# Attention and eight routed experts: two head groups' sums in one bank, lower copies first, places on GpSimd

## The diff under test

There are three parts. (1) The values of a head lie 25 columns apart in `va`, with 16 columns of zeros between; a matmul takes a window of 25 columns, with the zeros behind the values for an even group and ahead of them for an odd one, so two groups add up in one bank, in different rows. The copy to `av`, the transposition and the division are done once for two groups. (2) The rows of the experts lie in DRAM in falling order, and of a token's two copies the one for the expert of lower number is copy 0; expert 0 then has only copies 0. Of the last batch copies 0 are dispatched first, with a semaphore of their own, and expert 0's load waits for those and for all earlier batches; the load of expert 1 waits for the rest. Expert 0's first layer is issued in one piece. (3) For batches 0 to 5 ScalarE copies the ranks out of PSUM and GpSimd works out the places (`work_out_places`), in group 0 of the batch three later; dispatches stand in groups 1, 2 and 3, and for batch 5 five of eight in the group after the last head group and three in the one behind it. For all batches GpSimd works out the gates (`gates`, in place of `destinations`). The tiles `y` are the tiles `q`.

```diff
 SMALL = [
     (0, 0, "qv", "act", 1, 1), (0, 2, "logit", "dve", -2, 0), (0, 4, "avT", "dve", 0, 0), (0, 6, "oT", "act", -1, 0),
-    (1, 0, "out", "dve", -1, 0), (1, 2, "zT", "act", 2, 0), (1, 4, "avT", "dve", 0, 0), (1, 6, "qv", "act", 2, 0),
+    (1, 0, "out", "dve", -1, 0), (1, 2, "zT", "act", 2, 0), (1, 6, "qv", "act", 2, 0),
     (2, 0, "yT", "act", -1, 0), (2, 2, "hid", "act", -1, 0), (2, 4, "avT", "dve", 0, 0), (2, 6, "hid", "act", -1, 1),
-    (3, 0, "hid", "act", -1, 2), (3, 2, "hid", "act", -1, 3), (3, 4, "avT", "dve", 0, 0), (3, 4, "rank", "dve", -2, 0),
+    (3, 0, "hid", "act", -1, 2), (3, 2, "hid", "act", -1, 3), (3, 4, "rank", "act", -2, 0),
     (3, 6, "logT", "act", -1, 0),
 ]
 SMALL_APART = [
-    (1, 6, "rank", "dve", -2, 0), (3, 4, "zT", "act", 2, 0), (3, 6, "qv", "act", 2, 0),
+    (1, 6, "rank", "dve", -2, 0), (3, 4, "rank", "dve", -2, 0), (3, 4, "zT", "act", 2, 0), (3, 6, "qv", "act", 2, 0),
 ]
 ROUTE = {(0, 3): (2, 3), (0, 5): (4, 5), (0, 6): (6,), (0, 7): (7,),
          (2, 0): (8,), (2, 1): (9,), (2, 2): (10,), (2, 3): (11,), (2, 5): (12,), (2, 6): (13,),
-         (3, 0): (14,), (3, 1): (15,), (3, 5): (17, 18), (3, 6): (19, 20), (3, 7): (21,)}
+         (3, 0): (14,), (3, 1): (15,), (3, 2): (16,), (3, 5): (17, 18), (3, 6): (19, 20), (3, 7): (21,)}
...
+def pieces(b, g):
+    if b == NB:
+        table = {0: [(3, range(0, 5))], 1: [(3, range(5, 8))]}
+    elif b == NB + 1:
+        table = {0: [(3, range(0, 8))]}
+    else:
+        table = {1: [(3, range(0, 2))], 2: [(3, range(2, 5))], 3: [(3, range(5, 8))]}
+    return [(behind, rows) for behind, rows in table.get(g, []) if b - behind >= 0]
...
-            i = G - 1 if name == "avT" else b + ahead
-            if live(i, NG if name == "avT" else NB) and not apart(name, i, part):
+            i = G // 2 - 1 if name == "avT" else b + ahead
+            if live(i, NG // 2 if name == "avT" else NB) and not apart(name, i, part):
                 uses.append((name, reader, i, part))
     for at_g, at_j, name, reader, ahead, part in SMALL_APART:
-        if (at_g, at_j) == (g, j) and apart(name, b + ahead, part):
+        last_but_one = (name, at_g) == ("rank", 1)
+        if (at_g, at_j) == (g, j) and apart(name, b + ahead, part) and (name != "rank" or last_but_one == (b == NB)):
             uses.append((name, reader, b + ahead, part))
...
-        va = [sb(f"va{i}", [P, TT, NH, D + 1]) for i in range(3)]
+        va = [sb(f"va{i}", [P, TT, 16 + NH * VSTEP]) for i in range(3)]
...
-        y = [sb(f"y{i}", [P, TT, C]) for i in range(2)]
+        y = q
...
-                sp.dma_start(rec_l[r][:, :, :], rec_v[e]).then_inc(rl_in[r], 16)
+                sp.dma_start(rec_l[r][:, :, :], rec_v[NE - 1 - e]).then_inc(rl_in[r], 16)
...
+            def rows_in(i, done):
+                batches = (NB - 1 - i) // RECS + 1
+                return 16 * 2 * TT * batches - (16 * TT * (1 if done else 2) if (NB - 1) % RECS == i else 0)
             for i in range(RECS):
-                sp.wait_ge(rec_out[i], 16 * 2 * TT * ((NB - 1 - i) // RECS + 1))
+                sp.wait_ge(rec_out[i], rows_in(i, False))
+            sp.wait_ge(lower_out, 16 * TT)
             rows(0, 0)
+            sp.wait_ge(rec_out[(NB - 1) % RECS], rows_in((NB - 1) % RECS, True))
             rows(1, 1)
...
             def values(G, st):
+                n, b = G % 2, G // GB
                 if st == 0:
-                    need(pe, av_out, G)
+                    if n == 0:
+                        need(pe, av_out, G // 2)
                     pe.wait_ge(act_read, act_turn("qv", G // GB, 1))
                 pe.wait_ge(act_read, act_turn("exp", G, HG * st + HG - 1))
                 for h in range(HG):
-                    mm = pe.matmul(acc[32 * h:32 * h + D + 1, :], va[G // GB % 3][:, st, HG * (G % GB) + h, :],
-                                   probs[:, st, h, :], start=(st == 0), stop=(st == TT - 1))
+                    at = VSTEP * (HG * (G % GB) + h) + 16 * (1 - n)
+                    mm = pe.matmul(acc[32 * h:32 * h + VSTEP, :], va[b % 3][:, st, at:at + VSTEP], probs[:, st, h, :],
+                                   start=(n == 0 and st == 0), stop=(n == 1 and st == TT - 1))
                 mm.then_inc(av_part, 1)
...
             rows_T(0, 0)
-            first(0, 0, (0, 1))
+            first(0, 0, range(HC))
             rows_T(1, 1)
-            first(0, 0, (2, 3))
...
+                elif name == "rank":
+                    dst, src = ranks_s[:, :], src[:, 0:(TT + 1) * NE]
+                    need(act, route_done, i)
...
-                    if j == 1 and live(G - 1, NG):
+                    if j == 1 and G % 2 == 0 and live(G - 1, NG):
                         act.wait_ge(av_part, TT * G)
-                        need(act, dve_full, dve_turn("avT", G - 2))
+                        need(act, dve_full, dve_turn("avT", G // 2 - 2))
                         act.activation(av[:, :], acc, ACT.Copy).then_inc(av_out, 1)
...
-            def read_heads(G):
-                b, g = G // GB, G % GB
-                t4 = dve_bank("avT", G).rearrange("p (t h c) -> p t h c", t=TT, h=HG)
-                need(v, dve_read, dve_turn("avT", G - 1))
-                v.wait_ge(dve_full, dve_turn("avT", G))
-                v.reciprocal(inv_sum[:, :, :, :], t4[:, :, :, D:D + 1]).then_inc(inv_q, 1)
-                v.wait_ge(inv_q, G + 1)
-                if g == 0:
+            def read_heads(n):
+                b, part = n // 2, n % 2
+                t4 = dve_bank("avT", n).rearrange("p (t h q c) -> p t q h c", t=TT, h=HG, q=2)
+                need(v, dve_read, dve_turn("avT", n - 1))
+                v.wait_ge(dve_full, dve_turn("avT", n))
+                v.reciprocal(inv_sum[:, :, :, :].rearrange("p t (q h) c -> p t q (h c)", q=2), t4[:, :, :, :, D])\
+                    .then_inc(inv_q, 1)
+                v.wait_ge(inv_q, n + 1)
+                if part == 0:
                     need(v, act_full, act_turn("oT", b - 1))
-                v.tensor_tensor(o_tok[:, :, HG * g:HG * g + HG, :], t4[:, :, :, 0:D],
-                                inv_sum[:, :, :, :].broadcast_to([P, TT, HG, D]), ALU.mult).then_inc(dve_read, 1)
+                for q in range(2):
+                    at = 2 * HG * part + HG * q
+                    ins = v.tensor_tensor(o_tok[:, :, at:at + HG, :], t4[:, :, q, :, 0:D],
+                                          inv_sum[:, :, HG * q:HG * q + HG, :].broadcast_to([P, TT, HG, D]), ALU.mult)
+                ins.then_inc(dve_read, 1)
...
+                elif h == 12:
+                    last()
+                    need(v, route_done, i)
+                    v.tensor_tensor(pick_s[:, 0, :, :], pick[:, 0, :, :], pick[:, 1, :, :], ALU.max)
+                    step(v.tensor_tensor(pick_s[:, 1, :, :], pick[:, 0, :, :], pick[:, 1, :, :], ALU.min))
+                    last()
+                    for k in range(2):
+                        ins = v.tensor_tensor(chosen[:, k, :, :], falling[:, :, :].broadcast_to([P, TT, NE]),
+                                              pick_s[:, k, :, :].broadcast_to([P, TT, NE]), ALU.is_equal)
+                    step(ins)
...
                 elif h == 14:
                     v.wait_ge(egap_done, i + 1)
+                    need(v, gates_done, i)
                     step(v.tensor_scalar(den[:, :], e_gap[:, :], 1.0, None, ALU.add))
                 elif h == 15:
                     last()
-                    step(v.reciprocal(den[:, :], den[:, :]))
+                    v.reciprocal(den[:, :], den[:, :]).then_inc(den_done, 1)
                 elif h == 16:
                     last()
-                    need(v, rec_out[i % RECS], 16 * 2 * TT * (i // RECS))
-                    step(v.tensor_copy(rec[i % RECS][:, :, 0, C], den[:, :]))
-                    step(v.tensor_tensor(rec[i % RECS][:, :, 1, C], e_gap[:, :], den[:, :], ALU.mult))
+                    v.wait_ge(route_done, i)
...
-                        route(i, h)
+                        if h < 16 or h > 16 and i == NB - 1 or i == NB - 2:
+                            route(i, h)
...
+            def gates(k):
                 pool.wait_ge(mask_done, k + 1)
+                pool.tensor_tensor(share[:, 0, :], pick[:, 0, :, 0], pick[:, 1, :, 0], ALU.subtract)
+                pool.tensor_tensor(share[:, 1, :], pick[:, 1, :, 0], pick[:, 0, :, 0], ALU.subtract)\
+                    .then_inc(gates_q, 1)
+                pool.wait_ge(gates_q, 5 * k + 1)
+                pool.tensor_scalar(other[:, :, :], share[:, :, :], 0.0, 1.0, ALU.is_lt, ALU.mult).then_inc(gates_q, 1)
+                pool.tensor_scalar(share[:, :, :], share[:, :, :], 0.0, 1.0, ALU.is_gt, ALU.mult).then_inc(gates_q, 1)
+                pool.wait_ge(gates_q, 5 * k + 3)
+                pool.wait_ge(egap_done, k + 1)
+                pool.tensor_tensor(other[:, :, :], other[:, :, :],
+                                   e_gap[:, :].rearrange("p (a t) -> p a t", a=1).broadcast_to([P, 2, TT]), ALU.mult)\
```

(132 more changed lines are left out.)

## The program it belongs to

```python
def attention(x):                      # x: 8 x 512 x 128, 16 heads of 8; called on layernorm(x)
    x_h = x.reshape(b, t, h, d).transpose(0, 2, 1, 3)
    xw = jnp.einsum('bhtd,hde->bhte', x_h, w_att_val)
    att = softmax(jnp.einsum('bhte,bhse->bhts', xw, x_h) / jnp.sqrt(d), axis=-1)
    vx = (x @ wv_w.T + wv_b).reshape(b, t, h, d).transpose(0, 2, 1, 3)
    o = jnp.einsum('bhts,bhsd->bhtd', att, vx).transpose(0, 2, 1, 3).reshape(b, t, e)
    return o @ out_w.T + out_b

def ffn(x):                            # N = 4096 tokens, E = 8 experts, K = 2, CAP = 512, H = 512
    logits = relu(x @ rw1 + rb1) @ rw2 + rb2
    vals, ids = top_k(logits, K)
    probs_f, ids_f = softmax(vals).reshape(N * K), ids.reshape(N * K)
    m = one_hot(ids_f, E)
    pos_tok = take_along_axis(cumsum(m, axis=0) - 1, ids_f[:, None], axis=1)[:, 0]
    keep, pos_c = pos_tok < CAP, clip(pos_tok, 0, CAP - 1)
    disp = zeros((E, CAP, C)).at[ids_f, pos_c].add(repeat(x.reshape(N, C), K, axis=0) * keep[:, None])
    h = relu(einsum('enc,ech->enh', disp, ew1) + eb1[:, None, :])
    eo = einsum('enh,ehc->enc', h, ew2) + eb2[:, None, :]
    return (eo[ids_f, pos_c] * (probs_f * keep)[:, None]).reshape(Bx, Tx, K, C).sum(axis=2)

x = x + attention(layernorm(x))
x = x + ffn(layernorm(x))
```

## Baseline

| | before |
|---|---|
| time, median of 3 runs (range) | 561.48 us (559.53 to 562.16) |
| profiled execution: own time, span | 559.02 us, 557.3 us |
| busy in the span: TensorE, VectorE, ScalarE, GpSimd | 483.8, 424.6, 350.2, 312.0 us |
| 200 to 300 us: TensorE, VectorE, ScalarE, GpSimd | 99.84, 94.22, 84.37, 69.73 us of 100 |
| 430 to 460 us: TensorE, VectorE, ScalarE, GpSimd | 10.66, 9.88, 4.15, 20.34 us of 30, clock 0.69 |
| 460 to 500 us: TensorE, VectorE, ScalarE, GpSimd | 29.10, 11.11, 8.38, 14.54 us of 40, clock 0.81 |

### Profiler output for the unedited kernel

How to read it: one execution, slowest core, us unless ns; L and a number is a source line. 1 busy time by engine, 2 the same in 40 slices (tenths; PEclk the granted TensorE clock), 3 DMA queues, 4 the chain that set the end, 5 groups by cost and what they waited for, 6 DMA issues and landing times.

```text
span 557.3 us, 9764 instructions
## 1 busy us (share of the span) xinstructions
PE 483.8 (87%) x3039; PEld 171.2 (31%) x3039; DVE 424.6 (76%) x1023; ACT 350.2 (63%) x676; POOL 312.0 (56%) x677
## 2 busy tenths in 40 slices
PE   4699999999999999999999999999997601999920
PEld 2132222223322322332232233222223201677720
DVE  3899999988998999999999999989914330344463
ACT  2028888888788888788888887888795200322200
POOL 5966444645365667758775764873451773245540
PEclk9999999999999999999999999999999755999975
DMA  6346444466464536433342534243110002245258
GB/s 204 59 75 139 127 112 99 101 118 134 105 96 99 125 90 111 80 64 67 63 77 46 96 64 77 37 84 58 21 23 2 4 6 59 55 129 152 73 185 301
DMA packets 127915, 50.39 MB, mean 90 GB/s; under 512 B 105961, under 2 KB 120001, under 8 KB 127864
## 3 DMA queue, kind: packets, MB, share of 16 engines
q1 hardware_dynamic: 123064, 44.82, 37.5%
q0 software_dynamic: 3072, 2.52, 1.5%
q10 hardware_dynamic: 1728, 2.43, 1.2%
HBM read 13.64 MB, written 14.78 MB: 51 GB/s over the span
## 4 chain that ended last, share of the span: by engine, by line
PE 76%; POOL 5%; DMA 5%; issue 4%; DVE 4%; ACT 3%; SPq 2%; POOLq 0%; ACTq 0%; DVEq 0%
PE ps L445 21%; PE ps L424 16%; PE ps L435 12%; PE ps L546 5%; PE ps L560 5%; PE ps L489 5%; PE ps L451 4%; POOL dispatched_rows L1139 3%; PE ps L479 3%; ACT probs L612 2%; PE ps L484 2%; PE ps L493 1%; PE ps L498 1%; DMA probs<-expert_rows 1%; DMA x_all<-in_L_attn_x_dram 1%
## 5 line engine op out<-in xcount | busy, mean ns | idle before, releaser
L873 DVE TENSOR_REDUCE neg_max<-ps 128x1 f32<-128x512 f32 x512 | 323.2, 681 | 24.5 <-PE ps L435 22.3
L612 ACT ACTIVATE probs<-ps 128x512 f32<-128x512 f32 x512 | 276.7, 602 | 51.9 <-PE ps L424 50.9
L445 PE MATMUL ps<-probs,va 128*9 128x512 f32 x1024 | 133.9, 595 | 0.2 <-ACT probs L612 0.2
L435 PE MATMUL ps<-ks,qs 64*128 64x512 bf16 x512 | 127.1, 388 | 0.7 <-DVE neg_max L873 0.4
L424 PE MATMUL ps<-qm,ks 64*128 64x512 bf16 x512 | 119.5, 386 | 3.2 <-ACT probs L612 1.2
L424 PEld LDWEIGHTS ps<-qm,ks 64*128 64x128 bf16 x512 | 31.0, 93 | 172.6 <-ACT probs L612 141.0
L1139 POOL DMA_INDIRECT dispatched_rows<-rec,slot x64 | 64.2, 1003 | 29.1 <-issue 27.4
L1075 POOL TENSOR_SCALAR qa<-neg_max 128x16 bf16<-128x16 f32 x32 | 8.4, 263 | 99.8 <-DVE neg_max L873 99.8
L1180 POOL DMA_INDIRECT expert_rows<-y,meta x32 | 31.4, 982 | 40.5 <-DVE y L938 34.7
L435 PEld LDWEIGHTS ps<-ks,qs 64*128 64x128 bf16 x512 | 34.8, 96 | 22.1 <-DVE neg_max L873 15.8
L489 PE MATMUL ps<-yT,rw_s 128*128 128x512 f32 x64 | 37.2, 673 | 0.8 <-ACT yT L643 0.8
(11 more groups left out here) (140 smaller groups left out, 533.9 us busy)
## 6 DMA issues: line engine op xcount, KB each, us to landing
expert_rows<-blank SPq DMA_DIRECT2D x16, 256.0 KB, 2.9
w<-in_L_ffn_ew_dram SPq DMA_DIRECT2D x16, 256.0 KB, 3.2
probs<-expert_rows SPq DMA_DIRECT2D x16, 256.0 KB, 4.4
dispatched_rows<-blank SPq DMA_DIRECT2D x4, 520.0 KB, 3.1
rec_l<-dispatched_rows SPq DMA_DIRECT2D x8, 260.0 KB, 3.9
x_all<-in_L_attn_x_dram SPq DMA_DIRECT2D x8, 256.0 KB, 4.6
out_dram<-probs ACTq DMA_DIRECT2D x8, 256.0 KB, 4.8
dispatched_rows<-rec,slot POOLq DMA_INDIRECT x64, 2.2
```

The lines of the kernel that those rows point to most:

```text
L435: pe.matmul(dve_bank("plain", X, 2 * u + i), qs[X % 2][head, pair, tt * P:(tt + 1) * P], ks[X % 4][head, pair, :], start=True, stop=True). ...
L445: mm = pe.matmul(acc[32 * h:32 * h + D + 1, :], va[G // GB % 3][:, st, HG * (G % GB) + h, :], probs[:, st, h, :], start=(st == 0), stop=(s ...
L612: act.activation(probs[:, st, 2 * pair + i, :], act_bank("exp", G, 2 * j + i), ACT.Exp, scale=SCALE).then_inc(act_read, 1)
L873: v.tensor_reduce(neg_max[X % 2][:, pair, tt, i, :], dve_bank("plain", X, 2 * u + i), AXIS.X, ALU.max, negate=True).then_inc(dve_read, 1)
```

## Forecast, written ahead of the run

The prediction took TensorE to bound the attention and GpSimd's dispatches the way to the first expert: 561.5 - 8 (attention) - 6.5 (that way) = 547 us, 8 times in 10 between 541.5 and 553.

## On the chip

Run time went down by 1.5%.

| | before | after |
|---|---|---|
| time, median (range) | 561.62 us (559.53 to 562.16), 4 runs | 552.99 us (551.04 to 554.34), 4 runs |
| ratio to before, 95% interval | | 0.985 (0.981 to 0.989) |
| profiled execution: own time, span | 559.02, 557.3 us | 554.34, 552.6 us |
| first to last exponential (start to end) | 385.6 us | 383.9 us |
| first dispatch behind the last batch's statistics | 434.32 us | 434.36 us |

The profiled execution of before is 2.6 us under its median and that of after 1.3 us over, so the two traces differ by 4.7 us where the medians differ by 8.6. The other 3.9 us lie in executions of which there is no trace.

A forecast was written before the change was run, and what follows sets the result against it.

The forecast's parts named there:

- first term: Attention stage: 16 groups' transposes go, 9.4 us, less 1.5 us for wider value loads; net about 8 us.
- What leaves TensorE there leaves the time.: Attention, 200 to 300 us: TensorE, busy 99.84 of 100 us, has no room left, so removed transposes shorten the time, 9.4 us.
- The 25 columns: Attention's value matmuls load 25 columns instead of 9: at most 0.03 us in each of 128 sets, taken as 1.5 us.
- The way to the first expert: Last head to expert 0: seven fewer GpSimd dispatches, 8.9 us, less longer gate work; 6.5 us shorter.
- Expert 1's rows ... should hold nothing up: After attention: expert 1's rows come about 5 us after expert 0's, during expert 0's first layer, with no delay.
- The way to slower: Attention: GpSimd's places and gates, 27 us, delay maxima and scores, about 574 us; slower by over 0.5%: chance 0.03.

## Looking back

### Why the prediction was right in direction and wrong in its first term

Forecast were 547 us (541.5 to 553) from 561.5; measured were 552.99, at the very edge of the range, a gain of 8.6 us instead of 14.5. The main cause of the gain is the shorter way from the last head to the first expert, 7.3 us in the traces (35.8 to 28.5 us); the gain forecast in the attention, about 8 us, came out as 1.7 us there.

**The failed step: "What leaves TensorE there leaves the time."** It was read from TensorE's busy 99.84 us of 100 in the attention, and priced at 9.4 us for 64 transposes less, about 8 net. Part 1 (one copy, transposition and division for two groups) brought 1.7 us in the attention of the profiled executions and nothing that the times show: with part 1 undone alone (a copy, a transposition and a division for every group again) the kernel took 552.94 us, and the ratios to before, 0.9875 without part 1 and 0.985 with it, are 1.4 us apart, less than their intervals. The freed transposes had stood where TensorE would otherwise wait. A head group runs in eight slots, each with a pair of scores for ScalarE's exponentials. With three banks for ScalarE's exponentials, the second score of the next slot waits until the first exponential of this slot has read its bank, 1.14 us after that slot's first score, whether TensorE has transposes to do in between (1.13 us of work) or not. With three of four transposes left out of the kernel before, 7.1 us of TensorE's work, its time stayed (ratio 0.9987, 0.9965 to 1.0009): the slot with the transposes went from 1.13 to 0.80 us and the one behind it from 1.64 to 1.97. With maxima over half the keys, so less work for VectorE, these slots of the changed kernel did not move (2.66 us together); with a fourth bank for ScalarE on top of that, taken from VectorE, they fell to 2.43 us, and the attention, from first to last exponential, from 383.4 to 362.4 us.

**The sign that was missed** stands in the trace before: the weight load of the score behind the transposes is shown as released by an exponential, not by TensorE's own order. With maxima and exponentials halved in the kernel before, the same bracket, as long, names TensorE's own issue, so not the 0.17 us but the name is the sign:

```profile
238.58 0.10 PEld L424 LDWEIGHTS ps<-qm,ks 64*128 64x128 bf16 x2 [0.17 <-issue]
```

A busy share of 99% holds matmuls that are pipelined and whose ends are modelled, so short waits vanish in it: a score of the trace after is booked at 0.38 us from 248.43 us, though the next matmul starts 0.21 us behind it. After the change the share was 99.43%, with less work. The Trainium skill (Perfetto Trace Analysis, Identifying the Most-Contended Engine) says that matmul busy time is no good measure of how near a kernel is to its limit, because matmuls are pipelined; this trace agrees, by those two shares. The same page (Optimization Strategy) says that a gap repeating on the engine that should be full can mean too little buffer for the next tile; here it was one bank of PSUM for ScalarE, worth 21 us with the maxima halved, of which some 6 us in the slots of the freed transposes and most of the rest in slots that had waited before the change too.

**The 25 columns** that a value matmul loads in place of 9 were taken at 1.5 us in all, and that was right: in the median of all sets of eight it is 0.979 us before and 0.992 after, 1.7 us over 128 sets.

**The way to the first expert, forecast at 6.5 us shorter, was right within 0.8 us and is the main cause of the measured gain.** From the first dispatch behind the last batch's statistics to expert 0's transposes it took 35.8 us before and 28.5 after, 7.3 less: seven dispatches of 1.27 us are 8.9, and two rounds of gates took about 0.8 us more each (3.0 us from the last dispatch ahead of one to the next behind it, 2.2 before). With part 1 undone, the order of the rows, the dispatches and the places kept, the kernel was as fast as the full change (552.94 and 552.99 us). Of the seven, four are the last batch's copies for the higher experts (part 2) and three are dispatches of batch 5 that now come ahead of this stretch (part 3); that is counted in the program, and no run has one of the two parts alone. From the start of expert 0's transposes to the end the traced executions took 87.2 us before and 89.8 after, so 2.6 us of the 7.3 were lost again there, 1.8 of them ahead of expert 1. What is left is the 4.7 us between the traces; where the other 3.9 us between the medians lie, no trace shows.

**"Expert 1's rows ... should hold nothing up" was off by 1.8 us** in the profiled execution: from expert 0's transposes to expert 1's first matmul 9.2 us after and 7.5 before. Expert 0's first layer is now issued whole ahead of expert 1's transposes, so TensorE stands 0.73 us until ScalarE has copied them. By the traces the rest goes with the granted clock, which is at the lower of its levels, 1.2 GHz, until 469.75 us, 6.9 us behind the start of expert 0's transposes, and until 475.29 us before, 5.2 us behind it. With part 1 undone, so the same order, and 4.7 us at that level, it was 8.1 us: 2.2 us less at the lower level, 1.1 us less in all. No run put the old order back, so the split is read from the traces alone.

**The way to slower,** GpSimd's new work delaying the maxima, **did not come.** GpSimd was busy 331.6 us where it was 312.0, 19.6 us more of the 27 estimated; the attention with that work and with part 1 undone took 385.7 us from first to last exponential, before the change 385.6.

### What to carry to other kernels

A TensorE that is busy at 99% need not be the limit: before work is taken out of it, look at what released the matmul behind that work, and if that is another engine giving back a bank, the gain goes into the next wait. Take the work out alone first, even at the cost of stale data: it is one cheap run. In a serial tail, where one engine issues and the rest wait, counting the operations ahead of the next stage gave the price within 0.8 us (6.5 forecast, 7.3 measured).

### What was not expected of the hardware

One bank of PSUM more for ScalarE's exponentials and one less for VectorE's maxima, with whole exponentials and halved maxima, shortened the attention as much (383.4 to 362.4 us) as halving the exponentials did (to 362.3 us). TensorE's clock was granted at its lower level already at 428.8 us after and at 434.3 us before, so that the last output projection took 2.03 us and not 1.14; that ate 0.9 of the 1.2 us by which the last exponential came earlier (the attention was 1.7 us shorter but began 0.5 us later).
